# A cross-attention and ternary feed-forward layer on one core: batch 0 before the weight preparation, work of the second norm and of the row-sum product on other engines, a new order of issue

**Profile.** The page is one execution under the profiler, slowest core; times in us unless marked ns, Lnnn a source line. Parts: engine busy times, 40 slices in busy tenths (PEclk is TensorE's granted clock), DMA queues, the critical chain, the costliest instruction groups (busy, mean ns, idle before and its releaser), DMA issues.

```text
span 1680.4 us, 26220 instructions
## 1 busy us (share of the span) xinstructions
PE 1503.2 (89%) x8571; PEld 665.5 (40%) x8666; DVE 1383.0 (82%) x2466; ACT 1077.9 (64%) x1765; POOL 838.6 (50%) x587
## 2 busy tenths in 40 slices
PE   0167799999999999999999999999999999999984
PEld 0021244444344444444444444444434444444433
DVE  3256898988989988988988988898888998888851
ACT  7116367666677667666677666766667766666662
POOL 2211254566554545556565455556655444545454
PEclk9757899999999999999999999999999999999997
DMA  6443132332332333332322222333322233333000
GB/s 250 122 57 54 31 57 64 64 63 39 57 61 51 57 56 64 64 64 55 44 61 53 55 56 60 64 64 63 44 57 56 52 55 54 64 51 52 13 7 13
DMA packets 79717, 99.49 MB, mean 59 GB/s; under 512 B 9440, under 2 KB 59872, under 8 KB 78560
## 3 DMA queue, kind: packets, MB, share of 16 engines
q1 hardware_dynamic: 79584, 97.82, 29.8%
HBM read 38.80 MB, written 8.39 MB: 28 GB/s over the span
## 4 chain that ended last, share of the span: by engine, by line
PE 71%; DVE 13%; ACT 6%; issue 4%; SPq 2%; DMA 2%; POOL 1%; DVEq 0%; POOLq 0%; ACTq 0%
PE pv L434 13%; PE s L419 13%; PE s L393 12%; PE ring L464 12%; PE ring L509 6%; PE ring L370 5%; ACT region L653 3%; PE ring L443 2%; SPq L291 2%; PE ring L475 2%; ACT y_last L698 2%; PE ring L381 2%; PE ring L496 2%; DVE h_res L929 1%; DVE maxima L899 1%
## 5 line engine op out<-in xcount | busy, mean ns | idle before, releaser
L899 DVE TENSOR_REDUCE maxima<-s 128x1 f32<-128x512 f32 x1024 | 661.1, 684 | 129.6 <-PE s L393 124.6
L653 ACT ACTIVATE region<-s 128x512 f32<-128x512 f32 x1024 | 567.0, 598 | 137.2 <-PE s L419 131.3
L1116 POOL TENSOR_TENSOR region<-region 128x512 f32<-128x512 f32 x192 | 259.9, 1354 | 422.7 <-DVE region L973 412.4
L393 PE MATMUL s<-region 96*128 96x512 bf16 x1024 | 374.4, 390 | 49.0 <-DMA region<-parts 41.2
L419 PE MATMUL s<-region 97*128 97x512 bf16 x1024 | 351.7, 384 | 10.2 <-ACT region L653 9.5
L434 PE MATMUL pv<-region,v_ext 128*32 128x512 f32 x2048 | 276.0, 612 | 0.0
L1117 POOL TENSOR_TENSOR region<-region 128x512 f32<-128x512 f32 x192 | 244.7, 1274 | 0.0
L393 PEld LDWEIGHTS s<-region 96*128 96x128 bf16 x1024 | 94.6, 97 | 257.1 <-DVE maxima L899 103.6
L419 PEld LDWEIGHTS s<-region 97*128 97x128 bf16 x1024 | 97.8, 98 | 219.3 <-ACT region L653 119.6
L669 ACT ACTIVATE region<-ring 128x512 f32<-128x512 f32 x128 | 72.7, 593 | 124.0 <-PE ring L475 124.0
L1114 POOL TENSOR_TENSOR region<-region 128x1024 f32<-128x1024 f32 x64 | 149.3, 2355 | 2.5
(11 more groups left out here) (108 smaller groups left out, 1891.2 us busy)
## 6 DMA issues: line engine op xcount, KB each, us to landing
region<-parts SPq DMA_DIRECT2D x768, 64.0 KB
x_in<-in_x SPq DMA_DIRECT2D x32, 256.0 KB, 3.7
c_in<-in_ctx SPq DMA_DIRECT2D x32, 256.0 KB, 4.4
x_res<-in_x SPq DMA_DIRECT2D x32, 256.0 KB, 2.9
out<-o_sb SPq DMA_DIRECT2D x32, 256.0 KB, 3.1
region<-in_wg_t SPq DMA_DIRECT2D x2, 2048.0 KB, 9.7
region<-in_wu_t SPq DMA_DIRECT2D x2, 2048.0 KB, 12.7
region<-in_wd_t SPq DMA_DIRECT2D x1, 2048.0 KB, 11.4
```

The costliest lines, as they stand in the source:

```text
L393: pe.matmul(s1[p][:, :], q_stack[k][0:STACK, h, 128 * c:128 * (c + 1)], k_stack[k][0:STACK, h, :], start=True, stop=True).then_inc(s1_full ...
L653: act.activation(probs[:, n % 8, :], s2[n % 2][:, :], ACT.Exp, scale=SCALE).then_inc(exp_done, 1)
L899: dve.reduce_max(maxima[:, c, h:h + 1], s1[p][:, :], AXX).then_inc(s1_max[p], 1)
L1116: pool.tensor_tensor(o[:, :, 0, :], a[:, :, 0, :], a[:, :, 1, :], ALU.add)
```

**Old kernel.**

- median of 3 runs: 1683.28 us (1680.85 to 1684.06)
- the profiled execution: its own time / its span: 1682.25 us / 1680.4 us
- TensorE matmul busy: 1503.2 us, 89%
- VectorE busy: 1383.0 us, 82%
- ScalarE busy: 1077.9 us, 64%
- GpSimd busy: 838.6 us, 50%
- TensorE busy in 0 to 50, 50 to 100, 100 to 150, 150 to 200, 200 to 250 us: 2.59, 10.02, 40.13, 39.47, 44.08 us
- granted clock of TensorE in these stretches: 1.00, 0.60, 0.68, 0.83, 1.00
- in 850 to 1050 us: TensorE, VectorE, ScalarE, GpSimd busy: 195.12, 179.79, 137.29, 110.97 us
- in 1620 to 1680 us: TensorE busy: 35.42 us

**Task.**

```python
def layer(x, c):                                   # [32, 128, 512] each
    h = layernorm(x)                               # over the 512
    q, k, v = Wq @ h + bq, Wk @ c + bk, Wv @ c + bv    # 8 heads of 16 channels
    q, k = rope(q), rope(k)                        # half of each head's channels
    p = softmax(q^T k / 4)                         # 512 x 512 for each head
    x = x + Wo @ (p v) + bo
    y = layernorm(x)
    g, u = act_quant(y) @ tern(Wg).T, act_quant(y) @ tern(Wu).T     # 512 -> 2048
    z = fwht(silu(g) * u)                          # Walsh-Hadamard transform over 2048
    return x + act_quant(z) @ tern(Wd).T           # 2048 -> 512

tern(w)      = clip(round(w / mean|w|), -1, 1) * mean|w|
act_quant(a) = clip(round(a * s), -128, 127) / s   # s = 128 / max|a| of the row
```

**Patch.** The weights are prepared in the steps of the first batches, in pieces spread through the orders; each of the three matrices is staged in `region[1]` and `y_last`, one after the other, and the gate load is issued by ScalarE after x of batch 0. The product of the attention output with the inverse row sums goes to GpSimd. Centring and the scaled rounding of the second norm go to ScalarE. The row maxima become bf16 and are transposed as bf16. One small VectorE operation of the factors is dropped. The feed-forward's and attention's work is assigned to other places of each step, and the steps themselves begin at another point of the cycle, so the offsets of the PSUM ring change too.

```diff
-PIECES = (2, 2, 8)
+PIECES = (4, 4, 8)
-FIRST, LAST = -3, B + 4
+FIRST, LAST = -4, B + 4
...
-        maxima = sb("maxima", [128, KC, NH], F32)
+        maxima = sb("maxima", [128, KC, NH], BF16)
...
@@ sync
+            def load_weights(b, i, h):
+                if b != 0:
+                    return
+
+                sp.wait_ge(ternary, UPTO[i - 1] + 2 * (h + 1))
+                sp.nop(nofuse=True)
+                load_half(sp, i, h)
...
                 if part == 0:
                     wait(sp, s2_full, 32 * (b - 2))
                     sp.nop(nofuse=True)
-                    if b < 3:
-
-                        sp.wait_ge(ternary, UPTO[1] if b < 2 else UPTO[2])
-                        sp.nop(nofuse=True)
...
             def step(t):
                 stack_part(t + 1, 1)
                 stack_part(t + 1, 2)
                 stack_max(t)
+                load_consts(t + 2)
+                load_weights(t + 2, 1, 0)
+                load_weights(t + 2, 1, 1)
+                load_weights(t, 2, 1)
+                load(t + 3)
                 load_residual(t)
+                load_late_consts(t + 2)
                 store(t - 3)
-                load(t + 3)
+                load_weights(t + 1, 2, 0)
                 stack_part(t + 2, 0)
@@ tensor
                 for c in range(KC):
-                    last = pe.transpose(bank("mT")[0:NH, 128 * c:128 * (c + 1)], maxima[:, c, :], eye[:, :])
+                    last = pe.transpose(bank("mT")[:, :].bitcast(BF16)[0:NH, 128 * c:128 * (c + 1)], maxima[:, c, :],
+                                        eye_b[:, :])
...
+                attn_out(t - 1)
+                hadamard(t - 2, 0)
+                z_transpose(t - 2, 2)
+                score_max(t, 31)
+                hadamard(t - 2, 1)
+                max_transpose(t)
+                z_transpose(t - 2, 3)
+                hadamard(t - 2, 2)
+                hadamard(t - 2, 3)
+                score_max(t + 1, 0)
+                score_max(t + 1, 1)
+                xq_transpose(t - 1)
@@ scalar
+            def centre(b):
+
+                if not live(b):
+                    return
+                act.wait_ge(var2_done, b + 1)
+                act.activation(centred[:, :], h_res[:, b % 2, :], ACT.Identity, scale=-1.0, bias=mv2[:, 0:1]) \
+                   .then_inc(centred_done, 1)
+
+            def round_x(b):
+                if not live(b):
+                    return
+                act.wait_ge(centred_done, b + 1)
+                act.wait_ge(x_factor_done, b + 1)
+                act.activation(centred[:, :], centred[:, :], ACT.Copy, bias=ROUND, scale=sc2[:, 3:4]) \
+                   .then_inc(x_rounded, 1)
...
+                centre(t - 1)
+                round_piece(t + 1, 1, 1)
+                round_piece(t + 2, 0, 2)
+                y_out(t - 2, 1)
+                abs_piece(t + 3, 0, 2)
+                round_piece(t - 1, 2, 2)
+                max_out(t)
+                zT_out(t - 2, 3)
+                round_x(t - 1)
@@ vector
-                attn_chain.link(dve, dve.reciprocal(inv_sum[:, :], blocks[:, :, DH]))
-                attn_chain.link(dve, dve.tensor_tensor(
-                    mixed[:, :].rearrange("p (n g e) -> p n g e", g=2, e=DH)[:, :, g, :], blocks[:, :, 0:DH],
-                    inv_sum[:, :].unsqueeze(2).to_broadcast([128, 16, DH]), ALU.mult))
-                if g == 1:
-                    full(dve, "wo", b - 1)
-                    dve.transpose(attn[:, :], mixed[:, :]).then_inc(attn_done, 1)
+                dve.reciprocal(inv_sum[:, :], blocks[:, :, DH]).then_inc(inv_done, 1)
+
+            def turn_back(b):
+                if not live(b):
+                    return
+                full(dve, "wo", b - 1)
+                dve.wait_ge(mixed_done, 2 * b + 2)
+                dve.transpose(attn[:, :], mixed[:, :]).then_inc(attn_done, 1)
...
-                norm2_chain.link(dve, dve.tensor_scalar(centred[:, :], h, mv2[:, 0:1], None, ALU.subtract))
+
+            def absmax_x(b):
+                if not live(b):
+                    return
+                dve.wait_ge(centred_done, b + 1)
                 norm2_chain.mark(dve.tensor_reduce(sc2[:, 0:1], centred[:, :], AXX, ALU.max, apply_absolute_value=True))
...
-                norm2_chain.mark(dve.tensor_scalar(sc2[:, 3:4], sc2[:, 2:3], 128.0, rs2[:, 0:1], ALU.mult, ALU.mult))
-                link(dve.tensor_scalar(sc2[:, 4:5], sc2[:, 1:2], sc2[:, 1:2], 1.0 / 16384, ALU.mult, ALU.mult))
-                dve.tensor_scalar(half_gate[:, k:k + 1], sc2[:, 1:2], 1.0 / 128, w_half[:, 0:1], ALU.mult, ALU.mult)
-                dve.tensor_scalar(kappa[:, k:k + 1], sc2[:, 4:5], w_half[:, 1:2], None, ALU.mult)
+                dve.tensor_scalar(sc2[:, 3:4], sc2[:, 2:3], -128.0, rs2[:, 0:1], ALU.mult, ALU.mult) \
+                   .then_inc(x_factor_done, 1)
+                dve.tensor_scalar(half_gate[:, k:k + 1], sc2[:, 1:2], w_half[:, 0:1], None, ALU.mult)
+                dve.tensor_scalar(kappa[:, k:k + 1], sc2[:, 1:2], sc2[:, 1:2], w_half[:, 1:2], ALU.mult, ALU.mult)
...
                 full(dve, "xqT", b - 1)
-                norm2_chain.need(dve)
-                norm2_chain.link(dve, dve.tensor_scalar(centred[:, :], centred[:, :], sc2[:, 3:4], ROUND,
-                                                        ALU.mult, ALU.add))
+                dve.wait_ge(x_rounded, b + 1)
                 dve.tensor_scalar(xq[:, :], centred[:, :], ROUND + 127, ROUND, ALU.min, ALU.subtract) \
                    .then_inc(xq_done, 1)
...
+                gate_scale(t + 3)
+                up_scale(t + 1)
+                residual(t - 1)
+                clip_piece(t, 1, 2)
+                clip_piece(t - 1, 2, 0)
                 reduce_scores(t, 31)
+                clip_piece(t + 1, 1, 0)
+                clip_piece(t, 1, 3)
+                absmax_x(t - 1)
                 quant_factors(t - 1)
+                norm1_apply(t + 2)
+                clip_piece(t - 2, 2, 6)
                 quant_x(t - 1)
@@ gpsimd
+            def mix(b, g):
+                if not live(b):
+                    return
+                pool.wait_ge(inv_done, 2 * b + g + 1)
+                if g == 0:
+                    wait(pool, attn_done, b)
+                blocks = turned_pv[:, :].rearrange("p (n e) -> p n e", e=32)
+                pool.tensor_tensor(mixed[:, :].rearrange("p (n g e) -> p n g e", g=2, e=DH)[:, :, g, :],
+                                   blocks[:, :, 0:DH], inv_sum[:, :].unsqueeze(2).to_broadcast([128, 16, DH]),
+                                   ALU.mult).then_inc(mixed_done, 1)
...
             def step(t):
+                mix(t - 2, 0)
+                third_part(t)
+                mix(t - 2, 1)
+                hadamard_last(t - 3, 1)
+                rstd1(t + 1)
                 rstd2(t - 2)
                 hadamard_half(t - 2, 0)
-                rstd1(t + 2)
                 rest(t + 1)
                 hadamard_half(t - 2, 1)
                 hadamard_last(t - 2, 0)
-                hadamard_last(t - 2, 1)
-                third_part(t + 1)
```

More of the change, by code:

```diff
@@ L233, in staged @@
         def staged(i, j):
-            if i == 2 and j >= 6:
-                return y_last[:, 1024 * (j - 6):1024 * (j - 5)]
-            return piece(i, j, staging[i])
+            n = 8192 // PIECES[i]
+            if n * j >= 6144:
+                return y_last[:, n * j - 6144:n * (j + 1) - 6144]
+            return region[1][:, n * j:n * (j + 1)]
         def flat(w):
@@ L241, in piece_in, with load_half @@
         def piece_in(engine, i, j):
-            engine.wait_ge(w_in[i][2 * j // PIECES[i]], 32 if i == 2 and j >= 4 else 16)
+            h = 2 * j // PIECES[i]
+            engine.wait_ge(w_in[i][h], 16 * (h + 1))
+        def load_half(engine, i, h):
+            src, n = ((wg_t, HC), (wu_t, HC), (wd_t, IC))[i]
+            v = src.rearrange("(c p) n -> p c n", p=128)
+            dst = region[1][:, :].rearrange("p (c n) -> p c n", c=n)
+            half = slice(0, n // 2)
+            if h == 1:
+                half, rest = slice(n // 2, 3 * n // 4), slice(3 * n // 4, n)
+                engine.dma_start(y_last[:, :].rearrange("p (c n) -> p c n", c=n // 4), v[:, rest, :]) \
+                      .then_inc(w_in[i][h], 16)
+            engine.dma_start(dst[:, half, :], v[:, half, :]).then_inc(w_in[i][h], 16)
@@ L257, in _, with load_consts @@
[L257 to L264, removed]
+            def load_consts(b):
+                if b != 0:
+                    return
+                for dst, src in ((proj_w["rope"], w_rope_t), (proj_w["turn"], w_turn_t), (proj_w["pass"], w_pass_t),
+                                 (cos_s, cos_t), (sin_s, sin_t), (proj_w["v"], wv_t)):
+                    sp.dma_start(dst[:, :], src).then_inc(consts_in, 16)
+                for n, src in (("rope", b_rope), ("turn", b_turn), ("pass", b_pass)):
+                    sp.dma_start(proj_b[n][:, :], src).then_inc(consts_in, 16)
```

(155 more changed lines are left out.)

336 lines of the change are left out of this document (141 added, 195 removed).

**Effect.** Change in run time: -3.4%.

The changed kernel takes 1625.1 us (median of 4 runs, 1620.18 to 1631.17) against 1682.6 us before; the ratio is 0.966, with a 95% interval of 0.9626 to 0.9695. The profiled execution took 1624.36 us, with a span of 1622.6 us.

A forecast was written before the change was run, and what follows sets the result against it. The prediction took TensorE to set the pace in the steady part. From 1683 us it took off 38 us for the steady steps and 30 us for the start, giving 1615 us, range 1585 to 1660.

The forecast's parts named there:

- The end: At the kernel's end, one batch's butterflies on GpSimd and the down product run alone; this time was to stay.
- The steady gain: In steady steps, better order was to cut 46.8 us to 45.5 us: 1.3 us over 29 steps, 38 us.
- The work that leaves VectorE: In each steady step, 2.4 us goes from VectorE; not on the pace itself, it loosens row maxima and norm for TensorE.
- The two products: In each steady step, two products of 0.64 us each were to go from VectorE.
- what ScalarE and GpSimd take over: In each steady step, ScalarE was to gain about 1.2 us and GpSimd about 1.3 us, both having room.
- transposes of the maxima: On TensorE in each step, four bf16 transposes were to take 0.38 us where four f32 ones take 0.60 us.
- The wait ahead of the transposes of xq: On TensorE in each step, this 0.60 us wait might shrink or stay, as the norm's chain crosses to ScalarE twice.
- The start: Before steady steps, the first normalised batch was to come at about 30 us, not 50.7 us, giving 30 us of gain.
- The strongest way to a slower result: Engine exchanges hold TensorE up 1 us more a step and weight pieces eat the start's gain: 1713 us; slower, chance 0.07.
- The other half: At the start, weight pieces in the first steps were to eat the start's gain, within the 1713 us slower case.

**Why the prediction was right in its time, and where its steps missed.**

The forecast was 1615 us, from 1585 to 1660, faster with a chance of 0.91; measured are 1625.1 us. The main cause of the gain of 57.5 us is twofold and of nearly equal halves. By the trace, 30.4 us are gained at the start, because batch 0 goes through norm, projections and stacking before the up weights are ready. Another 28.5 us are gained in the steady steps (46.98 us each before, 45.96 after, 28 of them), because less work on VectorE and new orders of issue act together. In the new orders, having the moved work off VectorE and the maxima in bf16 is worth 1.41 us a step (of this 0.82 us for the product, 0.44 us for the centring, 0.13 us for the bf16 transposes), while the new orders without it lengthen the step by 0.39 us. The end gives 1.1 us back.

**The steady gain was put at 1.3 us a step over 29 steps, 38 us.** It is 1.02 us over 28, 28.5 us. This is the term that was mis-sized. Its base was an estimate of 2 us of idle time a step, of which somewhat more than half was to come, for a step of 45.5 us. The trace of the kernel before lists waits of TensorE of 1.17 us a step, and 0.98 us are left after: a wait of 0.23 us ahead of the output projection and one of 0.40 us ahead of the transposes of the maxima took the place of the 0.60 us ahead of xq. So only 0.2 us of the 1.02 us went from waits that the trace lists; where in the step the rest went was not taken apart. TensorE's busy time could not show the size: it was 195.12 of 200 us before and 195.57 after, while the step went down by 1 us. The Trainium skill, in Perfetto Trace Analysis, Identifying the Most-Contended Engine, says that matmul busy time is a poor measure of the distance to the peak, as matmuls are pipelined; this case's trace agrees by those two numbers.

**The work that leaves VectorE was said not to be on the pace by itself, only to loosen it.** That step failed, in both directions. In the new orders it is on the path, and to be counted by its place: with the product with the inverse row sums alone put back on VectorE a step takes 0.82 us more (1641.87 us in all); with centring and scaled rounding alone put back, 0.44 us more (1632.57 us), and by the trace this is the centring, 0.39 us ahead of the last row maxima, while the rounding behind them costs nothing. (The two kernels' times are 16.8 us and 7.5 us above the changed kernel's, less than 28 steps of 0.82 and 0.44 us, because batch 3's projections began 5.5 and 5.8 us earlier in their profiled executions.) In the old orders the same moved work cost time: with it alone, at the places that I gave it, the kernel took 1707.26 us against 1682.6, with a step of 47.80 us. TensorE then waited 0.46 us for the attention output, where it had not waited, 0.76 us for xq, where it was 0.60, and 0.22 us for a copy by ScalarE ahead of Hadamard matmuls, where it had not waited. And with the new orders and start but none of the moved work it took 1663.65 us, with a step of 47.37 us, 0.39 us longer than before the change. So neither the orders nor the moves brought the steady gain; each alone, as tried here, makes the step longer, and the two together gain 1.02 us a step. Better places for the moved work in the old orders were not searched for.

**The two products were priced at 0.64 us each, and what ScalarE and GpSimd take over at 1.2 and 1.3 us a step, with room for both.** ScalarE's two passes take 1.44 us a step and GpSimd's products 1.24 us. On VectorE in the new orders a product takes 0.48 us on average, not 0.64, so there the two cost it 0.97 us a step and not 1.28. Room was there in the new orders, where the listed waits of TensorE for ScalarE come to less than 0.1 us a step; in the old orders the wait of 0.22 us for ScalarE came with the moved work.

**TensorE was to save 0.22 us a step on transposes of the maxima.** With the maxima in f32 again a step takes 0.13 us more, 4 us over the 28 steps. The forecast took the difference of the recorded durations (0.60 us against 0.38). What counts is when the next instruction starts: 0.44 us after the first f32 transpose and 0.32 us after the first bf16 one, a difference of 0.12 us.

**The wait ahead of the transposes of xq was to shrink or stay.** It went away: in the old trace it was 0.60 us, in the new one none is shown, although the chain of the norm crosses to ScalarE twice. The residual now begins 1.23 us after the output projection (1023.85 less 1022.62) where it was 1.97 us (1025.59 less 1023.62), and two row-maxima matmuls stand ahead of these transposes; which of the two matters more was not tested. The new orders did this and not the moved work: with the orders new and the moved work put back the step shows no wait there either, and with the moved work in the old orders the wait grew to 0.76 us.

**The start was to give 30 us, with the first normalised batch at about 30 us.** It came at 32.97 us in place of 50.71 us, behind two gate pieces as forecast, and the start gave 30.4 us. That the sum is met to 0.4 us is luck in part, as the landing of batch 0's stack DMAs moved the first row-maxima matmul by up to 7 us from one profiled execution to another.

The path was named only in part: 17.7 us are gained at the norm and 8.7 us more up to the first row-maxima matmul (69.18 us against 95.55), where the issue of the stack DMAs no longer has weight loads inside it and the last of them lands in 10.46 us, not in 13.80. The last 4.0 us come between there and the projections of batch 3, where the granted clock is higher too (0.81 and 0.91 in 100 to 150 and 150 to 200 us, against 0.68 and 0.83); what the clock gave of them was not separated. With the new start and orders but none of the moved work these projections came 26.5 us earlier than before.

That the chain of batch 0 sets the start, and not the sum of the weight work, was tested: with the stack DMAs of batch 0 held until half of the up weights was ready the first of them went out 16.9 us later, and the kernel took 18.0 us more (1643.08 us) with the same steady step. The loads behind them on the queue were held too, so their share in this is not separated.

**The end was to stay.** It is 1.1 us longer, 165.2 us against 164.1.

**The strongest way to a slower result was that the exchanges between VectorE, ScalarE and GpSimd hold up TensorE by 1 us more in each step.** It did not come in the changed kernel, but in the old orders the moved work with its exchanges did make the step 0.82 us longer. How the new orders hide it in detail, call by call, was not taken apart. The other half, that the weight pieces in the first steps eat the start's gain, did not come: the start gave its 30.4 us with them in it.

**What to carry to other kernels.**

What work is worth that is moved off an engine depends on its place, and not only on its length. In this kernel 0.39 us of centring ahead of a result that the pacing engine waits for counted in full, 0.48 us of rounding a little later not at all, and a product well ahead of such a wait by about half (0.26 us of 0.52). Move and reorder together, and time both halves alone before one is given the credit; here each made the steady step longer by itself. In a pipeline over batches such as this one, the first batch's way to the first steady step was paid in full (16.9 us of delay cost 18.0 us), so anything that only a later stage needs belongs beside it, not ahead of it.

**What the runs showed of the hardware.**

The product of 128x256 f32 elements on VectorE took 0.42 us where GpSimd was idle and 0.79 us where GpSimd was at work on two tensors in SBUF. In the kernel before it took 0.64 us on average, from 0.42 to 1.53 us. Timeline of the kernel before, VectorE, 1020 to 1034 us (GpSimd idle from 1022.16 to 1027.61 us):

```profile
1022.31 0.42 DVE L913 TENSOR_TENSOR mixed<-turned_pv,inv_sum 128x256 f32<-128x256 f32 x1
```

and all engines, 1006 to 1009 us:

```profile
1005.39 2.13 POOL L1137 TENSOR_TENSOR region<-region,parts 128x1024 f32<-128x1024 f32 x1 [2.33 <-ACT parts L715]
...
1007.01 0.79 DVE L913 TENSOR_TENSOR mixed<-turned_pv,inv_sum 128x256 f32<-128x256 f32 x1
...
1007.48 1.46 POOL L1116 TENSOR_TENSOR region<-region 128x512 f32<-128x512 f32 x1
```

On GpSimd it took 0.62 us each time (0.617 to 0.623 us over all 64). The Trainium skill, in SBUF — State Buffer, SBUF: two separate sides, says that a VectorE operation with two SBUF inputs and a GpSimd operation take turns on a port pair that one of them holds for a whole instruction. The trace fits that in its direction: the product takes 0.37 us more beside GpSimd's instruction, and GpSimd's next one takes 1.46 us where the same form takes 1.27 us right after it. A full taking of turns is not shown: the product ends 0.28 us after GpSimd's instruction, less than the 0.42 us that it takes alone.

The landing of batch 0's stack DMAs differed between executions whose programs are the same up to there: the first row-maxima matmul began at 69.18 us in the changed kernel's profile and at 62.35 us and 62.49 us with the product or the norm put back. In the first the half load of the down weights, which shares the queue with them, took 14.8 us to land, in the others 10.9 and 9.1 us. A difference of this size could be most of the spread of 11 us among the changed kernel's four runs (1620.18 to 1631.17 us), of which only one has a trace, so this is not shown; what decides the landing was not tried.

Setting one row of ones, 4096 bf16 elements on one partition, took VectorE 3.47 us, three times, in the changed kernel, and one of them stood in the chain of batch 0's row maxima at 94.19 us. Before, GpSimd set the three rows in 12.56 us, at 31.56 us, ahead of that chain's row maxima.
